# Loads issued over the course of the first attention, filler matmuls in the prologue, and moved memset and mask work, in a two-layer decoder

## The chip, the cores and the metric

The kernel runs on one core of a Trainium2 chip. The metric is device time in microseconds of one execution; the median of three runs is given, and beside it one profiled execution, whose trace is what the rows below come from. TensorE (PE) does matmuls, VectorE (DVE) reductions and elementwise work, ScalarE (ACT) activations, GpSimd (POOL) the rest of the elementwise work; SyncE (SP) issues most transfers.

## What is computed

Input x is 16 sequences of 128 tokens with 128 features, and there is a context of the same shape. Two pre-norm layers follow one another. Only the first two blocks matter for the change:

```python
x = x + attention(layernorm(x), Wq, Wk, Wv, Wout)        # 16 heads of 8 features, full softmax
x = x + attention(layernorm(x), ctx, ctx) @ w_out.T + b  # the same, keys and values are the context
x = x + butterfly_ffn(layernorm(x))   # W_exp, 9 butterfly stages, bias, gelu, 9 stages, W_con, bias
x = x + gated_linear_attention_with_decay(layernorm(x))
x = x + autocorrelation_attention(layernorm(x), ctx)
x = x + mixture_of_8_experts(layernorm(x))
```

The nine stages up and nine stages down of the butterfly are linear, so the kernel folds them into the two weight matrices (`f.up`, `f.down_w`) and, for the input bias, into a bias row, instead of applying them to tokens.

## The kernel before

Each engine runs a program of its own, written out by hand, and semaphores tie them together. `attention` (from line 199) holds the programs of both attention blocks and the feed-forward block; those of the second and third part are appended to each engine's program.

**Attention.** A loop of V = 32 turns, one for each of 16 sequences in the self attention and then in the cross attention. In turn i TensorE computes, for each of four groups of heads, raw scores in bf16 for the row maxima (`scores`, L691, 512 columns, two banks `bank_s`, so that the second pair of groups, `scores(s, 1)`, waits until VectorE has reduced the first pair), puts the negated maxima into the banks `bank_t` (`maxima`, L704, 16 matmuls with `ident_b`), adds the exact scores (`shifted_scores`, L710, 32 matmuls), and later multiplies probabilities with values (`values`, L730) and projects (`mix`). VectorE reduces the maxima (`maximum`, L554) and closes the softmax; ScalarE takes the exponentials (`exps`, L473), copies banks and normalises (`normalise`, L445); GpSimd spreads the keys of one sequence over four masked copies (`mask_keys`, L332), and in the same loop, from turn 2, does the folding: `fold(step)` runs 36 steps, one in each turn below 16 and two from turn 16 on, so step k < 14 belongs to turn k + 2; stage s of the up fold takes steps 2s and 2s + 1, and stage s of the down fold steps 18 + 2s and 19 + 2s. `fold_bias` runs in turns 3 to 7 and 11 to 14.

**Rounds.** Four sequences at a time get their transposed normalised input, keys, queries and values by `fill(r)` on TensorE (transposes at L667, projections at L675, values at L672) and `copy_round(r)` on ScalarE. Rounds 0 to 3 (input, keys, queries, values of the first four sequences) and round 4 (the input of the next four) come in the prologue before the loop.

**Prologue.** GpSimd: small memsets (L380 to L382), then `ident_b`, the bf16 identity (L384), then the inverse deviations (`inverse`). VectorE: statistics of x as it arrives, then a memset of the value slots `m.v` (L605, 128 x 4096), two strided memsets of ones (L609, L610), two small operations on the decay and the gate bias, and the first maxima. ScalarE: exponential and logarithm of the decay (L485, L487), `normalise` of four sequences, `copy_round` 0 to 3, where the value round waits for the memset, `normalise` of four more, round 4, and eight decay masks for the later linear attention (L499), with the load of the exponential's table ahead of them. TensorE: `fill(0)` to `fill(3)`, `scores(0, 0)`, `fill(4)`, `scores(0, 1)`, then `maxima(0)`, `scores(1, 0)` and the loop.

**Loads.** SP issues in one go, without a wait, x, the projection weights and small constants, `f.up`, the nine up stages (512 KB each), bias tables, the context `m.ctx` (1 MB), the spread context keys `m.k_ctx` (4 MB in one transfer, L286), the down weights, biases and the five weights of the linear attention. After that it waits for the bias fold (L294 on), and issues each of the nine down stages into `f.w` when its up stage has been used (L300). Nothing else is in SP's program before the end of the 32 turns.

`spin(core, pe, bank, n)` (L151) issues n matmuls 128x128 of `ident_b` with itself into a bank whose content nobody reads; before the change it is called only in the second part.

## Time and profile before

| | |
|---|---|
| median of 3 runs | 513.85 us (512.46 to 515.97) |
| profiled execution, its own time | 515.74 us |
| its span, first to last instruction | 513.9 us |
| mean granted TensorE clock | 0.94 |
| busy: TensorE, VectorE, ScalarE, GpSimd | 87%, 67%, 49%, 41% |
| moved by DMA | 35.66 MB |

Microseconds in the trace count from the span's start. In a timeline a row is: start, duration, engine, line and operation, output and inputs, number of merged instructions, and in brackets how long the engine had idled and what ended that. The granted clock is given as a share of 2.4 GHz.

### The profile page before, as it was taken

How to read it: one execution, taken by the hardware profiler on the slowest of the kernel's cores; microseconds unless marked ns; L12 is line 12 of the kernel's file. 1: busy time of each engine (PE TensorE's matmuls, PEld its weight loads, DVE VectorE, ACT ScalarE, POOL GpSimd, SP SyncE). 2: the span in 40 equal slices, each digit the busy share in tenths (PEclk: the TensorE clock that was granted, in tenths of full speed). 3: DMA queues.
4: the chain of work that ended last, by engine and by line, in shares of the span. 5: the costliest groups of instructions: out<-in, count | busy, mean ns of one | idle time of the engine just before them, and what ended most of it. 6: DMA issues, size and time to landing. Idle time of an engine off the chain costs nothing.

```text
span 513.9 us, 14230 instructions
## 1 busy us (share of the span) xinstructions
PE 447.0 (87%) x5924; PEld 359.4 (70%) x5924; DVE 345.8 (67%) x890; ACT 253.4 (49%) x545; POOL 213.1 (41%) x242
## 2 busy tenths in 40 slices
PE   2797999999999999999999999999895774999940
PEld 1466778888787767688888888897794653767620
DVE  5654677788878664477777777979875878553114
ACT  4664666766655643565666566545162000444520
POOL 3534675787994244125111101311241002757530
PEclk9798999999999999999999999999898785899985
DMA  7993024220000030012000000010070100234407
GB/s 217 376 365 108 3 49 161 82 87 4 3 3 3 3 95 14 2 34 68 1 3 1 1 2 3 1 42 1 2 247 33 57 2 11 60 107 132 124 26 246
DMA packets 26808, 35.66 MB, mean 69 GB/s; under 512 B 5293, under 2 KB 18809, under 8 KB 26489
## 3 DMA queue, kind: packets, MB, share of 16 engines
q1 hardware_dynamic: 23720, 30.48, 17.9%
q0 software_dynamic: 1280, 2.71, 2.0%
q10 hardware_dynamic: 1744, 1.58, 0.9%
q8 instruction: 47, 0.77, 0.6%
q14 instruction: 17, 0.13, 0.1%
HBM read 29.17 MB, written 5.58 MB: 68 GB/s over the span
## 4 chain that ended last, share of the span: by engine, by line
PE 72%; DVE 16%; issue 4%; ACT 3%; DMA 3%; POOL 1%; SPq 1%; DVEq 0%; POOLq 0%; ACTq 0%
PE bank L1424 9%; PE bank L704 6%; PE bank L710 5%; PE bank L730 5%; PE bank L2011 5%; PE bank L691 4%; PE bank L2003 3%; PE bank L1468 3%; PE bank L785 3%; PE bank L1455 3%; PE bank L1497 3%; PE bank L1487 3%; PE bank L773 2%; DVE at_nmax L554 2%; PE bank L1476 2%
## 5 line engine op out<-in xcount | busy, mean ns | idle before, releaser
L554 DVE TENSOR_REDUCE at_nmax<-bank 128x4 bf16<-128x512 f32 x128 | 82.1, 683 | 32.9 <-PE bank L691 32.9
L473 ACT ACTIVATE at_p<-bank 128x512 f32<-128x512 f32 x128 | 70.3, 605 | 41.2 <-PE bank L710 41.2
L1278 POOL TENSOR_TENSOR li_yT<-li_yT,li_inv 128x512 f32<-128x512 f32 x16 | 20.3, 1268 | 91.0 <-DVE li_inv L1119 91.0
L704 PE MATMUL bank<-ident_b,at_nmax 128*128 128x128 bf16 x512 | 41.0, 224 | 0.6 <-ACT at_p L473 0.4
L1839 POOL DMA_INDIRECT mo_rows<-mo_table,mo_src_row x20 | 23.2, 1158 | 43.1 <-DVE mo_dst_row L2182 38.2
L704 PEld LDWEIGHTS bank<-ident_b,at_nmax 128*128 128x128 bf16 x512 | 32.3, 100 | 10.0 <-ACT at_p L473 7.6
L730 PE MATMUL bank<-at_p,at_v 128*32 128x128 f32 x1024 | 34.8, 276 | 3.4 <-issue 2.9
L2011 PE MATMUL bank<-mo_w,mo_h 128*128 128x128 f32 (+1 forms) x192 | 32.7, 291 | 0.3
L730 PEld LDWEIGHTS bank<-at_p,at_v 128*32 128x32 f32 x1024 | 26.1, 109 | 7.7 <-issue 3.1
L2011 PEld LDWEIGHTS bank<-mo_w,mo_h 128*128 128x128 f32 (+1 forms) x192 | 22.8, 168 | 11.9 <-issue 6.9
L332 POOL TENSOR_TENSOR at_k_j<-at_kT,at_mask 128x512 f32<-128x512 f32 x16 | 16.6, 1039 | 33.0 <-PE bank L710 30.2
L154 PE MATMUL bank<-ident_b 128*128 128x128 bf16 x334 | 28.9, 251 | 0.0
L1890 ACT ACTIVATE mo_xT<-bank 128x384 f32<-128x384 f32 (+1 forms) x8 | 3.5, 438 | 50.1 <-PE bank L1993 50.1
L2191 DVE SCALAR_TENSOR_TENSOR mo_y<-bank,mo_rows,mo_gb 128x128 f32<-128x128 f32 (+1 forms) x24 | 7.3, 346 | 31.0 <-PE bank L2011 30.9
L1119 DVE RECIPROCAL li_inv<-li_den 128x256 f32<-128x256 f32 x16 | 27.9, 1745 | 0.0
L1106 DVE TENSOR_TENSOR li_am<-bank,li_mask 128x512 f32<-128x512 f32 x32 | 20.6, 686 | 10.2 <-PE bank L1468 10.1
L1907 ACT ACTIVATE mo_h<-bank,mo_b 128x308 f32<-128x308 f32 (+1 forms) x32 | 16.7, 522 | 20.3 <-PE bank L2003 20.2
L154 PEld LDWEIGHTS bank<-ident_b 128*128 128x128 bf16 x334 | 25.1, 115 | 1.3 <-issue 0.8
L1848 POOL DMA_INDIRECT mo_planes<-mo_y,mo_dst_row x20 | 19.6, 980 | 14.1 <-DVE mo_y L2191 9.5
L2003 PE MATMUL bank<-mo_xT,mo_w 128*128 128x308 f32 (+1 forms) x64 | 22.8, 460 | 0.0
L1424 PEld LDWEIGHTS bank<-li_nT,li_wg 128*128 128x128 f32 x128 | 16.8, 192 | 7.7 <-issue 7.7
L710 PE MATMUL bank<-at_q,at_k_j 32*128 32x128 f32 x512 | 21.9, 288 | 0.0
(286 smaller groups left out, 1172.6 us busy)
## 6 DMA issues: line engine op xcount, KB each, us to landing
fo_w<-in_up_stages SPq DMA_DIRECT2D x9, 512.0 KB, 9.0
fo_w<-in_down_stages SPq DMA_DIRECT2D x9, 512.0 KB, 5.0
at_k_ctx<-in_ctx_heads SPq DMA_DIRECT2D x1, 4096.0 KB, 21.3
mo_w<-in_L_ffn_W SPq DMA_DIRECT2D x16, 256.0 KB, 3.1
mo_planes<-mo_zeros SPq DMA_DIRECT2D x1, 2048.0 KB, 7.6
mo_table<-mo_n SPq DMA_DIRECT2D x1, 1088.0 KB, 4.0
x<-in_x SPq DMA_DIRECT2D x4, 256.0 KB, 3.4
au_ctx<-in_ctx SPq DMA_DIRECT2D x4, 256.0 KB, 3.4
```

What stands on the lines that cost most here:

```text
L154: pe.matmul(bank[:, 0:128], core.ident_b[:, :], core.ident_b[:, :], start=True, stop=True)
L473: act.activation(m.p[:, s % 2, J * g:J * g + J, :], bank_t[g][:, :].rearrange("p (j t) -> p j t", j=J), ACT.Exp, scale=scale).then_inc(exp ...
L554: dve.tensor_reduce(m.nmax[:, s % 2, J * g:J * g + J], bank_s[g % 2][:, :].rearrange("p (j t) -> p j t", j=J), AX.X, ALU.max, negate=True) ...
L704: pe.matmul(bank_t[g][:, j * T:(j + 1) * T], m.nmax[:, s % 2, h:h + 1].to_broadcast([T, T]), core.ident_b[:, :], start=(j == 0), stop=Fals ...
L710: mm = pe.matmul(bank_t[g][:, j * T:(j + 1) * T], keys(s, g)[:, j, :], queries(s, g), start=False, stop=(j == J - 1), skip_group_check=True)
L730: mm = pe.matmul(bank_o[32 * c:32 * c + 32, half * T:half * T + T], m.v[:, g % 2, s % Q, h, :], m.p[:, s % 2, h, :], start=(odd == 0), sto ...
L1106: dve.tensor_tensor(am[:, half * i:half * i + half, :], bank_a[i][:, :].rearrange("p (h t) -> p h t", h=half), m.mask[:, half * i:half * i ...
L1119: dve.reciprocal(inv[:, :, :], den[:, :, :]).then_inc(inv_done, 1)
L1424: mm = pe.matmul(bank[:, c * T:(c + 1) * T], w[:, c * 128:(c + 1) * 128], nT[:, :], start=True, stop=True)
L1839: pool.indirect_dma_start(out=rows[:, pair, tile, :], out_offset=None, in_=table, in_offset=bass.IndirectOffsetOnAxis(ap=src_row[:, pair, ...
L2003: pe.matmul(bank_up[c % 2][:, 0:width(e)], w1[:, e % 2, c * 128:(c + 1) * 128], xT[:, e // 2 % 2, columns(e)], start=True, stop=True).then ...
L2011: mm = pe.matmul(y_bank(tile)[at, 0:D], h[:, c, cols], w2[:, e % 2, c, :], start=(c == 0), stop=(c == CH6 - 1))
```

## The change

- **SP**: up stages 0 and 1 are issued as before; up stage s from 2 on is issued after the first half of up fold s - 2 (`folded` at 2s - 3). The 4 MB of context keys become four transfers of 1 MB behind up stages 2 to 5; the context comes behind up stage 6; the bias exchange and the down weights behind up stage 5; down stages 0 to 2 behind up stages 6 to 8, down stages 3 to 6 at once after that; the small biases, down stages 7 and 8 and the weights of the linear attention last. The wait for the context keys in `scores` counts four transfers.
- **TensorE**: waits for `ident_b`, then 40 filler matmuls, `fill(0)`, 10 fillers, `fill(1)` to `fill(3)`, 6 fillers, `scores(0, 0)`, 10 fillers, `scores(0, 1)`, 10 fillers, `fill(4)`.
- **GpSimd** clears the value slots after its third small memset and before `ident_b`; VectorE's memset goes.
- **ScalarE**: one exponential of 128x1 ahead of the first `normalise`; the eight decay masks are made two at a time in turns 2, 4, 6 and 8, after that turn's `copy_round` and `normalise`.

```diff
--- before.py
+++ after.py
@@ -133,6 +133,7 @@
         self.rden = sb("at_rden", [T, G * J])
         self.o = sb("at_o", [T, G * J, DH])
         self.mask = sb("at_mask", [D, J])
+        self.warm = sb("at_warm", [T, 1])
         self.neg_mean = sb("at_neg_mean", [T, B])
         self.shift = sb("at_shift", [T, B])
         self.w_out = [sb(f"at_w_out{i}", [D, D]) for i in range(2)]
@@ -189,8 +190,8 @@
         (x_in0, x_in1, x_in2, x_in3, ident_in, proj_in, mask_in, out_in, decay_in, lin_in, ctx_in, k_ctx_in, up_in,
          down_in, bias_in, small_in, made, zeroed) = self.at[:18]
         ends = [(x_in0, 16), (x_in1, 16), (x_in2, 16), (x_in3, 16), (ident_in, 16), (proj_in, 48), (mask_in, 16),
-                (out_in, 32), (decay_in, 16), (lin_in, 48), (ctx_in, 32), (k_ctx_in, 16), (up_in, 16), (down_in, 16),
-                (bias_in, 48), (small_in, 48), (made, 4), (zeroed, 3)]
+                (out_in, 32), (decay_in, 16), (lin_in, 48), (ctx_in, 32), (k_ctx_in, 16 * GROUPS), (up_in, 16), (down_in, 16),
+                (bias_in, 48), (small_in, 48), (made, 5), (zeroed, 2)]
         ends += [(s, 32) for s in self.stage_in]
         ends += [(self.at[k], n) for k, n in AT_ENDS]
         self.resumed = [Resumed(s, n) for s, n in ends]
@@ -274,32 +275,46 @@
         for dst, src in ((lin.gap, "c_gap"), (lin.tri, "c_tri"), (lin.gate_bias, "gate_bias_col")):
             sp.dma_start(dst[:, :], a[src]).then_inc(lin_in, 16)
         sp.dma_start(f.up[:, :], a["L0_ffn_W_exp"]).then_inc(up_in, 16)
-        for stage in range(STAGES):
+        def up_stage(stage):
             sp.dma_start(f.w[:, stage, :, :].rearrange("p o n -> p (o n)"),
                          a["up_stages"][stage].partition_broadcast(D)).then_inc(stage_in[stage], 16)
+
+        def down_stage(stage):
+            sp.wait_ge(folded, 2 * stage + 1)
+            sp.dma_start(f.w[:, stage, :, :].rearrange("p o n -> p (o n)"),
+                         a["down_stages"][stage].partition_broadcast(D)).then_inc(stage_in[stage], 16)
+
+        def context_keys(g):
+            cols = slice(Q * g * J * T, Q * (g + 1) * J * T)
+            sp.dma_start(m.k_ctx[:, :, :, :].rearrange("p b j t -> p (b j t)")[:, cols], a["ctx_heads"][:, cols])\
+                .then_inc(k_ctx_in, 16)
+
+        up_stage(0)
         sp.dma_start(f.bias_lo[:, :], a["L0_ffn_b_exp"].rearrange("(h l) -> h l", l=1 << LO)).then_inc(bias_in, 16)
         sp.dma_start(f.w_lo[:, :, :, :].rearrange("p s o n -> p (s o n)"), a["bias_lo_stages"]).then_inc(bias_in, 16)
         sp.dma_start(f.w_hi[:, :, :, :].rearrange("p s o n -> p (s o n)"), a["bias_hi_stages"]).then_inc(bias_in, 16)
         sp.dma_start(m.w_out[1][:, :], a["L0_xattn_w_outT"]).then_inc(out_in, 16)
         sp.dma_start(m.bias[:, :], a["L0_xattn_b_out"].partition_broadcast(T)).then_inc(ctx_in, 16)
-        sp.dma_start(m.ctx[:, :, :], a["ctx_1024"].rearrange("b t d -> t b d")).then_inc(ctx_in, 16)
-        sp.dma_start(m.k_ctx[:, :, :, :].rearrange("p b j t -> p (b j t)"), a["ctx_heads"]).then_inc(k_ctx_in, 16)
-        sp.dma_start(f.down_w[:, :], a["W_conT"]).then_inc(down_in, 16)
-        sp.dma_start(f.up_bias[:, :], a["up_bias_col"]).then_inc(small_in, 16)
-        for i, src in enumerate(("L0_ffn_b_con", "L0_ffn_down_bias")):
-            sp.dma_start(f.out_bias[:, i, :], a[src].partition_broadcast(T)).then_inc(small_in, 16)
-        for dst, src in ((lin.wq, "lin_WqT"), (lin.wk, "lin_WkT"), (lin.wv, "lin_WvT"), (lin.wg, "lin_WgT")):
-            sp.dma_start(dst[:, :], a[src]).then_inc(lin.loaded, 16)
-        sp.dma_start(lin.wo[:, :, :], a["lin_WoT"].rearrange("(c p) e -> p c e", p=128)).then_inc(lin.loaded, 16)
-        sp.wait_ge(bias_folded, 2 * LO)
-        sp.dma_start(f.scratch[0:H3].rearrange("(h l) -> h l", l=1 << LO), f.bias_lo[:, :]).then_inc(bias_out, 16)
-        sp.wait_ge(bias_out, 16)
-        sp.dma_start(f.bias_hi[:, :], f.scratch[0:H3].rearrange("(h l) -> l h", l=1 << LO),
-                     allow_slow_non_contiguous=True).then_inc(bias_back, 16)
-        for stage in range(STAGES):
-            sp.wait_ge(folded, 2 * stage + 1)
-            sp.dma_start(f.w[:, stage, :, :].rearrange("p o n -> p (o n)"),
-                         a["down_stages"][stage].partition_broadcast(D)).then_inc(stage_in[stage], 16)
+        up_stage(1)
+        for stage in range(2, STAGES):
+            sp.wait_ge(folded, 2 * stage - 3)
+            up_stage(stage)
+            if stage < 2 + GROUPS:
+                context_keys(stage - 2)
+            if stage == 6:
+                sp.dma_start(m.ctx[:, :, :], a["ctx_1024"].rearrange("b t d -> t b d")).then_inc(ctx_in, 16)
+            if stage == 5:
+                sp.wait_ge(bias_folded, 2 * LO)
+                sp.dma_start(f.scratch[0:H3].rearrange("(h l) -> h l", l=1 << LO), f.bias_lo[:, :])\
+                    .then_inc(bias_out, 16)
+                sp.dma_start(f.down_w[:, :], a["W_conT"]).then_inc(down_in, 16)
+                sp.wait_ge(bias_out, 16)
+                sp.dma_start(f.bias_hi[:, :], f.scratch[0:H3].rearrange("(h l) -> l h", l=1 << LO),
+                             allow_slow_non_contiguous=True).then_inc(bias_back, 16)
+            if stage >= 6:
+                down_stage(stage - 6)
+        for stage in range(3, 7):
+            down_stage(stage)
         sp.wait_ge(bias_folded, 2 * (LO + HI))
         sp.dma_start(f.scratch[H3:2 * H3].rearrange("(h l) -> l h", l=1 << LO), f.bias_hi[:, :],
                      allow_slow_non_contiguous=True)\
@@ -308,6 +323,14 @@
         sp.dma_start(f.bias_col[:, :], f.scratch[H3:2 * H3].rearrange("(c p) -> p c", p=128),
                      allow_slow_non_contiguous=True)\
             .then_inc(bias_back, 16)
+        sp.dma_start(f.up_bias[:, :], a["up_bias_col"]).then_inc(small_in, 16)
+        for i, src in enumerate(("L0_ffn_b_con", "L0_ffn_down_bias")):
+            sp.dma_start(f.out_bias[:, i, :], a[src].partition_broadcast(T)).then_inc(small_in, 16)
+        for stage in range(7, STAGES):
+            down_stage(stage)
+        for dst, src in ((lin.wq, "lin_WqT"), (lin.wk, "lin_WkT"), (lin.wv, "lin_WvT"), (lin.wg, "lin_WgT")):
+            sp.dma_start(dst[:, :], a[src]).then_inc(lin.loaded, 16)
+        sp.dma_start(lin.wo[:, :, :], a["lin_WoT"].rearrange("(c p) e -> p c e", p=128)).then_inc(lin.loaded, 16)
         sp.wait_ge(bias_back, 32)
         sp.wait_ge(folded, 4 * STAGES)
         sp.wait_ge(x_done, V)
@@ -380,9 +403,10 @@
         pool.memset(core.eps[:, :], EPS).then_inc(made, 1)
         pool.memset(core.neg_half[:, :], -0.5).then_inc(made, 1)
         pool.memset(core.ones[:, :], 1.0).then_inc(made, 1)
+        pool.memset(m.v[:, :, :, :, :], 0.0).then_inc(made, 1)
         pool.wait_ge(ident_in, 16)
         pool.tensor_copy(core.ident_b[:, :], core.ident[:, :]).then_inc(made, 1)
-        pool.wait_ge(made, 4)
+        pool.wait_ge(made, 5)
         inverse(0)
         inverse(1)
         residual(0)
@@ -453,7 +477,7 @@
                 act.activation(m.nT[:, :], bank[:, :], ACT.Copy).then_inc(copied, 1)
             elif kind == "v":
                 if g == 0:
-                    act.wait_ge(zeroed, 3)
+                    act.wait_ge(zeroed, 2)
                 if g >= 2:
                     act.wait_ge(pv_done, Q * (g - 1))
                 act.activation(value_slots(m.v[:, g % 2, :, :, :]),
@@ -485,6 +509,8 @@
         act.activation(lin.decay[:, :], lin.decay[:, :], ACT.Exp, scale=-1.0).then_inc(raised, 1)
         act.wait_ge(raised, 1)
         act.activation(lin.decay[:, :], lin.decay[:, :], ACT.Ln, bias=1.0).then_inc(raised, 1)
+        act.wait_ge(made, 2)
+        act.activation(m.warm[:, :], core.neg_half[:, 0:1], ACT.Exp)
         for s in range(Q):
             normalise(s)
         for r in range(Q):
@@ -493,11 +519,15 @@
             normalise(s)
         copy_round(Q)
         normalise(2 * Q)
-        act.wait_ge(decay_ready, 3)
-        act.wait_ge(lin_in, 48)
-        for h in range(H4):
-            act.activation(lin.mask[:, slot(h), :], lin.gap[:, :], ACT.Exp, scale=lin.decay[:, h:h + 1])\
-                .then_inc(raised, 1)
+
+        def decay_masks(first):
+            if first == 0:
+                act.wait_ge(decay_ready, 3)
+                act.wait_ge(lin_in, 48)
+            for h in (first, first + 1):
+                act.activation(lin.mask[:, slot(h), :], lin.gap[:, :], ACT.Exp, scale=lin.decay[:, h:h + 1])\
+                    .then_inc(raised, 1)
+
         def gelu(q, c):
             act.wait_ge(up_done, CH * q + c + 1)
             if q == 0 and c == 0:
@@ -515,6 +545,8 @@
                 copy_round(round_at[i])
             for s in norm_at.get(i, ()):
                 normalise(s)
+            if i % 2 == 0 and 2 <= i < 2 + H4:
+                decay_masks(i - 2)
             if i == V - 1:
                 act.wait_ge(down_turned, 1)
                 act.activation(f.down[:, :, :], bank_r[:, :].rearrange("p (c d) -> p c d", c=CH), ACT.Copy)\
@@ -602,8 +634,7 @@
             for b in range(Q * g, Q * g + Q):
                 dve.bn_stats(core.stats[:, b, :], core.x[:, b, :]).then_inc(stat, 1)
             vary(g)
-        dve.memset(m.v[:, :, :, :, :], 0.0).then_inc(zeroed, 1)
-        dve.wait_ge(zeroed, 1)
+        dve.wait_ge(made, 4)
         ones = m.v[:, :, :, :, :].rearrange("p s b h w -> p (s b h w)")\
             .rearrange("p (a k w) -> p a k w", k=4, w=16)
         dve.memset(ones[:, :, 0, DH:DH + 1], 1.0).then_inc(zeroed, 1)
@@ -684,7 +715,7 @@
                 if s < B:
                     pe.wait_ge(k_made, s + 1)
                 elif s == B:
-                    pe.wait_ge(k_ctx_in, 16)
+                    pe.wait_ge(k_ctx_in, 16 * GROUPS)
             if s or pair:
                 pe.wait_ge(maxed, G * s + 2 * pair)
             for g in (2 * pair, 2 * pair + 1):
@@ -788,15 +819,20 @@
                 mm.then_inc(down_done, 1)
 
         pe.wait_ge(ident_in, 16)
+        pe.wait_ge(made, 5)
+        spin(core, pe, bank_t[3], 40)
         fill(0)
         pe.wait_ge(proj_in, 48)
+        spin(core, pe, bank_t[3], 10)
         for r in range(1, Q):
             fill(r)
+        spin(core, pe, bank_t[3], 6)
         scores(0, 0)
+        spin(core, pe, bank_t[3], 10)
+        scores(0, 1)
+        spin(core, pe, bank_t[3], 10)
         fill(Q)
-        scores(0, 1)
         pe.wait_ge(copied, Q)
-        pe.wait_ge(made, 4)
         maxima(0, range(G))
         scores(1, 0)
         for i in range(V):
```

## Rows read from the trace of the kernel before

**Rows 1.** The page: busy share of TensorE, and its slices for granted clock and DMA.

```profile
PE 447.0 (87%) x5924; PEld 359.4 (70%) x5924; DVE 345.8 (67%) x890; ACT 253.4 (49%) x545; POOL 213.1 (41%) x242
...
PEclk9798999999999999999999999999898785899985
DMA  7993024220000030012000000010070100234407
```

**Rows 2.** The page: chain that ended last, by engine.

```profile
PE 72%; DVE 16%; issue 4%; ACT 3%; DMA 3%; POOL 1%; SPq 1%; DVEq 0%; POOLq 0%; ACTq 0%
```

**Rows 3.** Timeline of the prologue, all engines, 0 to 25 us.

```profile
0.81 0.20 POOL L382 MEMSET ones<- 128x128 f32 x1
...
4.33 0.29 POOL L384 CAST ident_b<-ident 128x128 bf16<-128x128 f32 x1 [3.32 <-DMA ident<-in_c_ident]
...
5.57 0.21 ACT L487 ACTIVATE li_decay<-li_decay 128x8 f32<-128x8 f32 x1
...
7.60 1.65 ACT L445 ACTIVATE at_n<-x,at_shift,rstd 128x128 f32<-128x128 f32 x4 [1.82 <-POOL at_shift L324]
...
9.39 1.09 PE L667 MATMUL bank<-ident,at_n 128*128 128x128 f32 x4 [9.39 <-ACT at_n L445]
...
11.25 2.05 PE L675 MATMUL bank<-at_nT,at_wk 128*128 128x512 f32 x2 [0.78 <-ACT at_nT L453]
...
12.72 3.47 DVE L605 MEMSET at_v<- 128x4096 f32 x1 [0.80 <-issue]
...
15.84 0.40 PE L691 MATMUL bank<-at_k_j,at_q 32*128 32x512 bf16 x2
...
16.63 0.60 ACT L459 ACTIVATE at_v<-bank 128x512 f32<-128x512 f32 x1 [0.99 <-DVE at_v L610]
...
20.46 2.06 PE L704 MATMUL bank<-ident_b,at_nmax 128*128 128x128 bf16 x16
...
21.02 1.28 ACT L499 ACT_TABLE_LOAD   x1
...
22.32 2.44 ACT L499 ACTIVATE li_mask<-li_gap,li_decay 128x128 f32<-128x128 f32 x8
...
22.46 2.30 PE L710 MATMUL bank<-at_q,at_k_j 32*128 32x128 f32 x32
...
24.79 2.07 ACT L473 ACTIVATE at_p<-bank 128x512 f32<-128x512 f32 x4
```

**Rows 4.** Timeline of TensorE in turns 0 to 5.

```profile
26.66 1.08 PE L675 MATMUL bank<-at_nT,at_wk 128*128 128x512 f32 x2
...
39.22 1.28 PE L710 MATMUL bank<-at_q,at_k_j 32*128 32x128 f32 x32
...
44.24 0.42 PE L730 MATMUL bank<-at_p,at_v 128*32 128x128 f32 x8 [2.94 <-issue]
...
48.35 1.60 PE L710 MATMUL bank<-at_q,at_k_j 32*128 32x128 f32 x32
...
53.84 1.28 PE L710 MATMUL bank<-at_q,at_k_j 32*128 32x128 f32 x32
```

**Rows 5.** Windows of 41.3 to 49 us: busy of each engine (count), granted clock, DMA share, GB/s.

```profile
41.30:44.20 2.90, 0.00 (x0) 0.00 (x0) 0.00 (x0) 0.69 (x2) 2.90 (x4) 1.00 0.80 289
...
45.50:49.00 3.50, 3.50 (x34) 3.24 (x35) 1.83 (x6) 1.42 (x3) 0.00 (x0) 0.52 0.05 13
```

**Rows 6.** The page: DMA queue of instructions, and the issue of the context keys.

```profile
q8 instruction: 47, 0.77, 0.6%
...
at_k_ctx<-in_ctx_heads SPq DMA_DIRECT2D x1, 4096.0 KB, 21.3
```

**Rows 7.** Groups of GpSimd, shapes kept apart: its largest memset; busy us, mean ns.

```profile
L979 POOL MEMSET au_bias_k<- 128x512 f32 x1 | 0.5, 527 | 0.0
```

**Rows 8.** Timeline of ScalarE in two undisturbed turns of the loop.

```profile
60.21 1.57 ACT L473 ACTIVATE at_p<-bank 128x512 f32<-128x512 f32 x3 [0.78 <-PE bank L710]
...
65.42 1.57 ACT L473 ACTIVATE at_p<-bank 128x512 f32<-128x512 f32 x3 [0.78 <-PE bank L710]
```

## The prediction

> **What bounds the kernel now.** I read the chain that ended last first: 72% of the span is TensorE work [rows 2], and TensorE is busy 87% of it [rows 1]. So a microsecond is won where TensorE waits, or where it runs at the lower of its two clock levels. The slices of the page show where that lies in the part that the change touches: the first slice has TensorE nearly idle, slices 2 and 4 have a mean granted clock of 0.7 and 0.8, and the DMA digits 7 9 9 3 say that the transfers are crowded into the first 45 us [rows 1]. Two stretches follow from that.
>
> The prologue, up to the first exponentials at 24.79 us [rows 3]. VectorE's memset (12.72 to 16.19) stands ahead of the first maxima, whose scores are there at 16.24 at the latest; it also holds the value copy to 16.63, behind which come the four normalisations, `fill(4)` and, in TensorE's order, `scores(0, 1)`. The matmuls are slow: the key projection takes 2.05 us where the same shape takes 1.08 later [rows 3, 4], the 32 matmuls of L710 take 2.30 us where 1.28 is usual [rows 3, 4]. And the table load (21.02) with the eight masks (22.32 to 24.76) ends just as the exponentials begin [rows 3].
>
> The stall in turn 3. L710 starts at 39.22 for turn 3 and at 48.35 for turn 4: 9.13 us, where undisturbed turns lie 5.21 apart (two starts of the exponentials, 60.21 and 65.42) [rows 4, 8]. TensorE stands still for 2.94 us in the middle of a burst of 32 value matmuls, at 44.24 eight of them are still to come, released by nothing that the profile knows ("issue") [rows 4]. No semaphore is waited for inside that burst, so an operand can't be the reason; its instructions are. In those 2.9 us the DMA engines are busy 0.80 [rows 5]. Then the clock is 0.52 from 45.5 to 49 [rows 5]. The instruction queue carried 47 packets in 0.77 MB [rows 6], 16.4 KB each, so every such packet is a piece of the program which TensorE, with 2 x 5924 of the instructions [rows 1], needs most of.
>
> Beside these sentences, the Trainium skill (Runtime: NRT & Kernel Launch, Instruction fetch mechanics) says that the program is streamed in 16 KiB blocks, which fits the packet size, and that crossing a block is mostly hidden, which speaks against a stall of 2.94 us from this cause. By that rule the stall has another reason and stays; that is the second rival below.
>
> **The prologue after the change, step by step.** GpSimd's memset of 4096 columns: its memset of 512 takes 0.527 [rows 7], eight of them 4.2 us; VectorE's own takes 3.47 for all [rows 3]. I take 3.5, because a 128-column one takes 0.20 and a 512 one 0.53 [rows 3, 7], so some 0.09 us is fixed and 0.85 ns per column remain. It starts at 1.01, when L382 is done, ends at 4.5 (5.2 at the upper bound), then `ident_b` takes 0.29: 4.85 (5.5). GpSimd's next work, `inverse(0)`, releases the first normalisation at 7.60 [rows 3], 2.1 us after even the later end, and waits for VectorE's statistics in any case, so I put the memset at nothing there; were it to push `inverse(0)`, every microsecond would be one on the path.
>
> The 40 fillers start at 4.9. Sixteen matmuls of the same shape take 2.06 us in the slow prologue [rows 3], 0.129 each: 5.2 us for 40. At the usual speed the same kind would take about half. They end at 10.1 if the clock stays low, at about 9.3 if it rises on the way; `fill(0)` can start at 9.39, with the inputs ready at 9.25 [rows 3]. I take 9.5, a loss of 0.1, bounds 0 and 0.9 (1.5 with the slow memset).
>
> From there I take the higher clock level: before, TensorE's first work was at 9.39 and it waited again and again [rows 3]; now it works from 4.9, 4.5 us earlier, and fillers stand in most of its waits. `fill(0)` then takes half of its 1.09, 0.55, and ends at 10.05; copy 0.6 (as L459's 0.60) with 0.1 at each end: 10.8; keys 1.08: 11.9; copy 0.65; `mask_keys(0)` on GpSimd about 1.2 with hand-over: 13.8. Queries and values are done on TensorE by then (11.9 + 2 x 1.0 = 13.9), then 6 fillers, 0.4: the first scores at 14.2 instead of 15.84. The rest of the path is VectorE: two maxima at 0.65 each start 0.45 after the scores, 14.65 to 15.95; `scores(0, 1)`, 0.45; two more maxima to 17.7. Before, `fill(4)` came between; now it lies beside: the value copy, free of the memset, is at about 14.3, four normalisations take 1.65 to 16.1, the 10 + 10 fillers 1.3 lie in TensorE's wait for VectorE, `fill(4)` ends at 17.3. Last `maxima` group 0.3, `scores(1, 0)` 0.45: L710 starts at 18.6 instead of 22.46, and takes 1.28 instead of 2.30: the exponentials start at 19.9 instead of 24.79. Gain 4.9.
>
> Masks. Their block of 3.74 us (21.02 to 24.76) leaves; it lay beside `fill`, `maxima` and L710, and with these done at 19.9 it would have been the late one, so removing it is what makes the 4.9 whole. In the loop two masks take 2.44 / 4 = 0.61. ScalarE waits 0.78 for L710 before each turn's exponentials [rows 8], and the masks stand there: hidden with 0.17 to spare. Cost 0; if that cover is gone, 4 x 0.2 = 0.8. The early exponential of 128x1 costs one table load, 1.28 [rows 3], after the logarithm ends at 5.78; it is done by 7.3, and the normalisation waits until 7.60: 0. The Trainium skill (ScalarE: Activation LUTs, What ACT_TABLE_LOAD costs) puts 1.38 us of drain on top of the load. Rows 3 show 21.02 + 1.28 = 22.30 and the first mask at 22.32, so no such drain. By the page the early load would end at 5.8 + 2.66 = 8.5, the path would be 0.9 us longer, and the sum 505.9.
>
> **The loads.** What SP now waits for: `folded` at 2s - 3 comes in turn 2s - 2, its stage is used in turn 2s + 2, four turns or 20.8 us later. A burst of 1.5 MB at the pace of the context keys (4 MB in 21.3 us [rows 6]) takes 8 us. The context (turn 10, used in 14) and the keys (last part turn 8, used by `scores(16, 0)` in 14) have as much. Down stages 2 to 6 and up 8, 3 MB in turn 14, take 16 us; the first is used in turn 20. The tightest is the bias exchange: issued in turn 8 behind 1.5 MB, used in turn 11, 15.6 us for 8 + some 4. If that were late, GpSimd would stand at the bias fold, with `mask_keys` behind it and then TensorE's scores; bound 3 us. All these waits are SP's, and nothing else is queued behind them. I take 0. POOL's own queue and ScalarE's carry no transfer here.
>
> **The stall.** With the bursts short and 10 us apart, I take it as gone: 9.13 - 5.21 = 3.92 for turn 3, and 53.84 - 48.35 = 5.49 less 5.21 = 0.28 for the slow start of the next [rows 4], together 4.2. Bounds 0 and 4.2. What is late next is only the normal pace.
>
> **Sum.** 515.74 (the profiled execution, span 513.9 and 1.8 around it) - 4.9 - 4.2 = 506.6. The median of the runs shown is 1.9 lower: 504.7. Part of the spread of those runs (512.46 to 515.97) may be that stall being shorter, so I say 505.0.
>
> **Rivals.**
> 1. The fillers don't bring the clock up in time. For: sixteen matmuls from 20.46 on and the 32 after them were slow with TensorE at work [rows 3]. Against: between 16.24 and `fill(4)` the code's order left TensorE idle, and now that time is shorter and filled. Then `fill(0)` starts at 10.1, fillers cost 0.13 each; the first scores are 0.7 later than before (16.6), the memset is still gone (maxima 17.0 to 18.3, scores 0.6, maxima 18.9 to 20.2), L710 starts at 21.3 and takes 2.3: 23.6, gain 1.2. 515.74 - 1.2 - 4.2 - 1.9 = 508.4.
> 2. The stall stays, or moves: packets of the program get behind one of the new bursts, or DMA wasn't the cause. For: it is one occurrence, and the new bursts fill the DMA engines as well while they last. Against: it came only after more than 30 us of crowding (digits 9 9 3) [rows 1], and no new burst before turn 14 lasts over 8 us by my price. 515.74 - 4.9 - 1.9 = 508.9.
> 3. Slower: an instruction packet is caught behind each burst. Its place is the seven even turns 2 to 14, its price 4.2 each. From three such stalls on (12.6 against 4.2 + 4.9) the change loses: 517; with all seven it is 505 + 29 = 534. Against: TensorE needs a new packet of 16.4 KB about once a turn, and the crowding of the first three slices [rows 1] delayed only one of them visibly.
> 4. No change: 1 and 2 together, 512.7.
> 5. More is won (GpSimd's and VectorE's own hold-ups shrink, the following turns, too): 501.5.
>
> **How the numbers follow.** Forecast 0.55, rival 1 0.14, rival 2 0.17, rival 3 0.03, rival 4 0.05, rival 5 0.06. The forecast's own spread is 503 to 507.5 (filler loss 0.9, masks 0.8, noise 1.5). The range 501.5 to 510.5 holds it with rivals 1 and 2, and leaves out 3, 4 and part of 5. A measurement of this kernel tells about 1% from no change, 5.1 us, so faster means under 508.7. That cuts rivals 1 and 2 about in half: faster 0.55 + 0.06 + 0.16 = 0.77, same 0.15 + 0.05 = 0.20, slower 0.03.
>
> **What would show it.** In the changed profile: GpSimd's memset about 3.5 us; fillers from 4.9 to about 9.5; the key projection near 1.1 us; the first exponentials at 19 to 20.5; no "issue" idle of over 1 us on TensorE before 60 us; L710 starts 5.2 apart from turn 3 on; ScalarE still waiting for L710 after the masks. Wrong if L675 takes 2 us, if a gap of about 3 us lies in some burst up to 130 us, if GpSimd idles on a fold's transfer, or if the first exponentials are early and later turns give it back.

## The result, and the profile after

The changed kernel takes 507.17 us (505.49 to 508.65, 4 runs), the kernel before beside it 513.15 us (511.73 to 515.97, 4 runs): ratio 0.9879, 95% interval 0.9838 to 0.9919. In a later series it was 0.9861 (0.9822 to 0.9901). So it is 1.2 to 1.4% faster. Forecast were 505.0 us within 501.5 to 510.5. The profiled execution of the changed kernel is its slowest, 508.65 us with a span of 506.9.

The page after, the lines that answer to [rows 1] and [rows 2]:

```profile
PE 448.9 (89%) x6000; PEld 362.8 (72%) x6000; DVE 342.4 (68%) x889; ACT 253.5 (50%) x546; POOL 216.7 (43%) x243
...
PEclk9999999999999999999999999998997985799995
DMA  7115347752000030040000000010242000234417
...
PE 72%; DVE 17%; issue 4%; ACT 3%; DMA 3%; POOL 1%; SPq 0%; DVEq 0%; POOLq 0%; ACTq 0%
```

The clock is at 9 through the whole first part where it had a 7 and an 8, and the DMA work that was crowded into slices 1 to 3 is now spread over slices 1 to 10.

The prologue, in the timeline of the changed kernel (lines have moved: L667 is now L698, L675 L706, L691 L722, L710 L741, L473 L497, L154 L155):

```profile
0.95 3.51 POOL L406 MEMSET at_v<- 128x4096 f32 x1
...
4.89 4.42 PE L155 MATMUL bank<-ident_b 128*128 128x128 bf16 x40 [4.89 <-POOL ident_b L408]
...
6.27 1.28 ACT L513 ACT_TABLE_LOAD   x1
...
7.56 0.20 ACT L513 ACTIVATE at_warm<-neg_half 128x1 f32<-128x1 f32 x1
...
9.45 1.11 PE L698 MATMUL bank<-ident,at_n 128*128 128x128 f32 x4
...
11.25 1.12 PE L706 MATMUL bank<-at_nT,at_wk 128*128 128x512 f32 x2
...
14.16 0.60 ACT L483 ACTIVATE at_v<-bank 128x512 f32<-128x512 f32 x1 [0.29 <-PE bank L703]
...
14.39 0.40 PE L722 MATMUL bank<-at_k_j,at_q 32*128 32x512 bf16 x2
...
18.52 1.27 PE L741 MATMUL bank<-at_q,at_k_j 32*128 32x128 f32 x32
...
19.83 2.06 ACT L497 ACTIVATE at_p<-bank 128x512 f32<-128x512 f32 x4 [1.14 <-PE bank L741]
```

A `...` stands for rows left out, here and below. Against [rows 3], the value copy comes at 14.16 instead of 16.63 and the first exponentials at 19.83 instead of 24.79: 4.96 us.

The loop, turns 3 to 5, and the small gap that is left:

```profile
34.33 1.28 PE L741 MATMUL bank<-at_q,at_k_j 32*128 32x128 f32 x32
...
34.64 0.68 ACT L528 ACTIVATE li_mask<-li_gap,li_decay 128x128 f32<-128x128 f32 x2
...
35.52 1.57 ACT L497 ACTIVATE at_p<-bank 128x512 f32<-128x512 f32 x3 [0.20 <-PE bank L741]
...
39.04 1.28 PE L741 MATMUL bank<-at_q,at_k_j 32*128 32x128 f32 x32
...
44.22 1.28 PE L741 MATMUL bank<-at_q,at_k_j 32*128 32x128 f32 x32
...
86.26 0.64 PE L761 MATMUL bank<-at_p,at_v 128*32 128x128 f32 x14 [0.39 <-issue]
```

The two masks take 0.68 and leave ScalarE 0.20 of its wait. Turn 5 starts at 44.22 instead of 53.84 [rows 4]: 9.6 us ahead. That is the forecast's 9.1 and a little more. The more is this: the forecast took 5.21 us as the pace of turn 3 without a stop, and it is 4.71 here (34.33 to 39.04). But the span is only 7.0 shorter. A gap of 0.39 us takes a part of the lead, and most of the rest goes in the last part, which the change doesn't touch: VectorE's first operation on the router's result and its first on an expert's output, in the kernel before (first two rows) and after, with first and last start:

```profile
L2064 DVE TENSOR_TENSOR mo_p<-bank,ro_br x1: 292/292/292, 391.8 to 391.8; 128x128 f32<-128x128 f32 x1
...
L2191 DVE SCALAR_TENSOR_TENSOR mo_y<-bank,mo_rows,mo_gb x24: 331/347/357, 447.8 to 495.4; 128x128 f32<-128x128 f32 x16, 52x128 f32<-52x128 f32 x8
```

```profile
L2100 DVE TENSOR_TENSOR mo_p<-bank,ro_br x1: 292/292/292, 382.6 to 382.6; 128x128 f32<-128x128 f32 x1
...
L2227 DVE SCALAR_TENSOR_TENSOR mo_y<-bank,mo_rows,mo_gb x24: 332/346/358, 440.4 to 488.0; 128x128 f32<-128x128 f32 x16, 52x128 f32<-52x128 f32 x8
```

The lead is 9.2 us at the first pair (391.8 - 382.6) and 7.4 at the second (447.8 - 440.4). In windows of the two traces the last stretch at the lower clock level (1.2 GHz) ahead of the experts lasts 20.3 us after and 17.0 before:

```profile
424.50:441.50 17.00, 9.81 (x104) 8.01 (x104) 13.99 (x34) 1.36 (x4) 7.35 (x6) 0.50 0.09 20
```

```profile
416.70:437.00 20.30, 14.28 (x132) 11.44 (x133) 15.83 (x37) 2.78 (x7) 10.85 (x9) 0.50 0.10 27
```

The lower level doesn't last longer in all, though. Over the whole stretch from the first of those rows to the second the mean granted clock is 0.73 in both kernels. It lies elsewhere: the last low stretch holds 14.28 us of matmuls after and 9.81 before, and over the whole stretch TensorE is busy 1.3 us longer (windows, before and after):

```profile
391.80:447.80 56.00, 35.80 (x438) 28.18 (x439) 44.29 (x136) 6.01 (x13) 14.52 (x14) 0.73 0.10 33
```

```profile
382.60:440.40 57.80, 37.12 (x438) 28.93 (x438) 44.28 (x135) 5.98 (x13) 14.54 (x14) 0.73 0.10 32
```

### The profile page after: what moved, and what is told of

It reads as the page before. It is cut to its first block, busy times and chain, and to the rows that moved or that the text cites. A ratio compares the mean times of both kernels' runs of the same rounds, so it can differ in the third digit from the quotient of the medians.

```text
span 506.9 us, 14385 instructions
## 1 busy us (share of the span) xinstructions
PE 448.9 (89%) x6000; PEld 362.8 (72%) x6000; DVE 342.4 (68%) x889; ACT 253.5 (50%) x546; POOL 216.7 (43%) x243
## 4 chain that ended last, share of the span: by engine, by line
PE 72%; DVE 17%; issue 4%; ACT 3%; DMA 3%; POOL 1%; SPq 0%; DVEq 0%; POOLq 0%; ACTq 0%
PE bank L1460 9%; PE bank L735 6%; PE bank L761 5%; PE bank L2047 5%; PE bank L741 5%; PE bank L722 4%; PE bank L2039 4%; PE bank L1504 3%; PE bank L816 3%; PE bank L1491 3%; PE bank L1533 3%; DVE at_nmax L586 3%; PE bank L1523 3%; PE bank L804 2%; DVE mo_reached L2141 2%
## 5 line engine op out<-in xcount | busy, mean ns | idle before, releaser
L497 ACT ACTIVATE at_p<-bank 128x512 f32<-128x512 f32 x128 | 70.3, 605 | 39.1 <-PE bank L741 39.1
L1314 POOL TENSOR_TENSOR li_yT<-li_yT,li_inv 128x512 f32<-128x512 f32 x16 | 20.3, 1270 | 90.9 <-DVE li_inv L1155 90.9
L155 PE MATMUL bank<-ident_b 128*128 128x128 bf16 x410 | 35.7, 253 | 4.9 <-POOL ident_b L408 4.9
L735 PE MATMUL bank<-ident_b,at_nmax 128*128 128x128 bf16 x512 | 39.5, 220 | 0.2 <-DVE at_nmax L586 0.2
L155 PEld LDWEIGHTS bank<-ident_b 128*128 128x128 bf16 x410 | 31.7, 117 | 6.3 <-DMA ident<-in_c_ident 4.9
L2047 PE MATMUL bank<-mo_w,mo_h 128*128 128x128 f32 (+1 forms) x192 | 33.8, 298 | 0.3
L1943 ACT ACTIVATE mo_h<-bank,mo_b 128x308 f32<-128x308 f32 (+1 forms) x32 | 16.7, 522 | 22.5 <-PE bank L2039 22.4
L1142 DVE TENSOR_TENSOR li_am<-bank,li_mask 128x512 f32<-128x512 f32 x32 | 20.6, 686 | 10.6 <-PE bank L1504 10.5
L2039 PE MATMUL bank<-mo_xT,mo_w 128*128 128x308 f32 (+1 forms) x64 | 23.9, 479 | 0.0
L383 POOL TENSOR_TENSOR fo_part<-fo_w,fo_down_w 128x1024 f32<-128x1024 f32 x9 | 21.3, 2363 | 0.6
```

The costliest lines, as they stand in the source:

```text
L155: pe.matmul(bank[:, 0:128], core.ident_b[:, :], core.ident_b[:, :], start=True, stop=True)
L383: pool.tensor_tensor(f.part[:, :, :], f.w[:, stage, :, :], over(row[:, :], 2), ALU.mult)\
L497: act.activation(m.p[:, s % 2, J * g:J * g + J, :], bank_t[g][:, :].rearrange("p (j t) -> p j t", j=J), ACT.Exp, scale=scale).then_inc(exp ...
L735: pe.matmul(bank_t[g][:, j * T:(j + 1) * T], m.nmax[:, s % 2, h:h + 1].to_broadcast([T, T]), core.ident_b[:, :], start=(j == 0), stop=Fals ...
L2039: pe.matmul(bank_up[c % 2][:, 0:width(e)], w1[:, e % 2, c * 128:(c + 1) * 128], xT[:, e // 2 % 2, columns(e)], start=True, stop=True).then ...
L2047: mm = pe.matmul(y_bank(tile)[at, 0:D], h[:, c, cols], w2[:, e % 2, c, :], start=(c == 0), stop=(c == CH6 - 1))
```

## The experiments

Twelve runs in three series of their own; each ratio is against the kernel before in the same series (its medians there: 513.77, 512.67 and 514.97; 513.15 for the first row), so kernels of different series are compared by ratio. The first exponentials are those of the one profiled execution.

| kernel | first exponentials, us | median, us | ratio (95% interval) |
|---|---|---|---|
| changed | 19.83 | 507.17 | 0.9879 (0.9838 to 0.9919) |
| loads_only | 24.27 | 514.26 | 1.0008 (0.9975 to 1.0042) |
| prologue_only | 19.32 | 507.99 | 0.9883 (0.9842 to 0.9924) |
| no_fillers | 23.49 | 512.35 | 0.9975 (0.9943 to 1.0007) |
| fillers_only | 24.81 | 514.19 | 0.9997 (0.9970 to 1.0025) |
| masks_in_prologue | 20.98 | 508.14 | 0.9896 (0.9835 to 0.9957) |
| memset_on_vector | 23.38 | 511.65 | 0.9973 (0.9940 to 1.0005) |
| fill_before_scores | 20.90 | 508.98 | 0.9922 (0.9890 to 0.9953) |
| keys_in_one_burst | 19.41 | 508.04 | 0.9899 (0.9820 to 0.9979) |
| loads_by_turn | 19.33 | 507.29 | 0.9878 (0.9836 to 0.9919) |
| by_turn_early_fillers | 19.48 | 506.68 | 0.9854 (0.9818 to 0.9890) |
| after_again (the changed kernel) | 19.39 | 507.12 | 0.9861 (0.9822 to 0.9901) |
| before_again (the kernel before) | 24.36 | 510.36, one run | |

### The loads by themselves, and everything but the loads

loads_only is the kernel before with SP's new program and the wait for four transfers:

```diff
-        for stage in range(STAGES):
-            sp.dma_start(f.w[:, stage, ...], a["up_stages"][stage]...)
...
-        sp.dma_start(m.k_ctx[...], a["ctx_heads"]).then_inc(k_ctx_in, 16)
+        for stage in range(2, STAGES):
+            sp.wait_ge(folded, 2 * stage - 3)
+            up_stage(stage)
...
```

> The kernel before with the new order of SP's loads alone. Theory (the stall is an instruction packet held up by crowded transfers): the gap of 2.94 us in turn 3 is gone, first exponentials stay at about 24.8 us, time 3 to 4.2 us below before (about 509.5). Rival (the stall has another cause): a gap of about 3 us stays in the first turns, time within 1 us of before.

The big gap is gone from its profile, and yet it is no faster: 1.0008, and the interval ends at -0.25%, 1.3 us. In its profile TensorE has smaller gaps under the new bursts instead, 0.2 us at 88.7 and 0.45 at 108.0. A gain of 4.2 us in the median is excluded.

prologue_only is the changed kernel with the old SP program, the reverse:

> The changed kernel with the old order of loads. Theory: first exponentials at about 19.8 us as in the changed kernel, but a gap of 2 to 4 us on TensorE between 30 and 45 us, because the transfers still crowd until then; with 76 more matmuls ahead the gap stands at another place of the program. Time 4.9 us below before, about 508.5. Rival (the stall hangs on the place in the program or on the pace of the prologue, not on the transfers): no gap, time about 504.5 to 507.

```diff
-        for stage in range(2, STAGES):
-            sp.wait_ge(folded, 2 * stage - 3)
-            up_stage(stage)
...
+        sp.dma_start(m.k_ctx[...], a["ctx_heads"]).then_inc(k_ctx_in, 16)
...
-                    pe.wait_ge(k_ctx_in, 16 * GROUPS)
+                    pe.wait_ge(k_ctx_in, 16)
```

Its ratio, 0.9883, is the changed kernel's 0.9879. It has one gap, 0.8 us long, at 46 us, where the theory wanted 2 to 4. So the prologue gives what the change as a whole gives, and the loads nothing that can be measured; the intervals are some 2 us wide to each side.

A second profile of both kernels:

> The kernel before, a second profile. Theory (the stall comes from crowding by the old order and is there in most executions): a gap of 1 to 4 us on TensorE at a block's end between 30 and 50 us. Rival (the first profile was an unlucky one): no gap there, first block ends passed without a stop.

It fell to the rival. TensorE goes through turns 2 and 3 without a stop (L710 starts 5.21 and 4.71 apart), although the DMA engines are as busy as in the first profile, whose share is 0.82 from 26 to 41 us and 0.80 from 41 to 44 (windows):

```profile
33.54 1.28 PE L710 MATMUL bank<-at_q,at_k_j 32*128 32x128 f32 x32
...
38.75 1.28 PE L710 MATMUL bank<-at_q,at_k_j 32*128 32x128 f32 x32
...
43.46 1.28 PE L710 MATMUL bank<-at_q,at_k_j 32*128 32x128 f32 x32
```

```profile
26.00:41.00 15.00, 14.05 (x264) 10.72 (x264) 9.09 (x18) 9.27 (x20) 5.17 (x4) 1.00 0.81 321
41.00:44.00 3.00, 3.00 (x47) 2.53 (x47) 1.92 (x5) 2.36 (x6) 2.92 (x5) 1.00 0.84 305
```

That execution took 510.36 us, 5.4 less than the one on which the prediction was built (515.74). It also prices the stall: turn 3 took 9.13 us with it and 4.71 without, the next turn 5.49 and 5.17 (43.46 to 48.63), together 4.7 us.

> The changed kernel, a second profile and more rounds. Theory (the new bursts, above all the 3 MB in turn 14, delay packets as well): gaps of 0.5 to 2 us at block ends between 80 and 125 us, time 1.1 to 1.3% below before. Rival (the new order is free of them): no gap, time 1.5 to 1.9% below before.

The changed kernel's second profile has the gaps that the theory wanted, with nothing that a semaphore explains:

```profile
98.38 0.50 PE L741 MATMUL bank<-at_q,at_k_ctx 32*128 32x128 f32 x6 [0.40 <-issue]
...
105.12 0.41 PE L761 MATMUL bank<-at_p,at_v 128*32 128x128 f32 x3 [0.98 <-issue]
```

### What the gaps are

Their place in the program says it. Count TensorE's matmuls and weight loads from the start to a gap, by the windows of each trace (PE count + PEld count): 679 in the kernel before, 682 and 930 in fillers_only, 1178 in prologue_only, 2408 and 3150 in loads_only, 2656 and 3644 in no_fillers, 2663 in the changed kernel, 3157 and 3405 in after_again and in memset_on_vector, 3405 in masks_in_prologue, 3898 in fill_before_scores, 3898 and 4144 in keys_in_one_burst. The rows of the kernel before, of fillers_only (two), of prologue_only and of fill_before_scores:

```profile
0.00:43.00 43.00, 26.94 (x339) 18.69 (x340) 24.52 (x72) 24.73 (x50) 19.65 (x32) 0.92 0.87 306
```

```profile
0.00:37.90 37.90, 26.90 (x341) 19.96 (x341) 22.05 (x66) 22.17 (x45) 16.41 (x29) 0.91 0.91 322
0.00:45.80 45.80, 34.09 (x465) 26.05 (x465) 26.95 (x78) 26.58 (x54) 21.11 (x34) 0.93 0.85 299
```

```profile
0.00:46.00 46.00, 37.78 (x589) 29.41 (x589) 28.12 (x87) 29.98 (x61) 29.15 (x40) 1.00 0.85 298
```

```profile
0.00:118.60 118.60, 109.11 (x1949) 86.59 (x1949) 81.65 (x231) 77.70 (x161) 81.69 (x97) 1.00 0.47 151
```

Every one is, within 6, 680 plus a multiple of 247.5 (1178 - 930 = 248; 3405 - 3157 = 248; 3898 - 680 = 13 x 247.5), whatever the time and whatever line stands there: matmuls of values, scores, maxima and projections all were hit. fillers_only is the telling one: 76 fillers more ahead, and the first gap stays at the 680th instruction, which is now another line. The Trainium skill (Runtime: NRT & Kernel Launch, Instruction fetch mechanics) has blocks of 256 instructions, which with some eight other instructions in a block is this spacing. That crossing a block is mostly hidden agrees too: the queue carried 47 packets [rows 6], and up to 135 us a profile shows none, one or two such gaps.

And a packet of the instruction queue comes shortly ahead of the gap's end. DMA of the kernel before from 41.3 to 44.3 us, and of the changed kernel from 80 to 85.1:

```profile
DMA packets 675, 0.86 MB, mean 287 GB/s; under 512 B 56, under 2 KB 330, under 8 KB 674
...
q8 instruction: 1, 0.02, 1.9%
```

```profile
DMA packets 415, 1.06 MB, mean 208 GB/s; under 512 B 32, under 2 KB 32, under 8 KB 414
...
q8 instruction: 1, 0.02, 1.2%
```

Packet by packet, the first lies from 41.98 to 42.90 us, inside the gap, and TensorE goes on at 44.24, 1.34 us after its end. The second lies from 84.05 to 85.01, ahead of the gap (85.87 to 86.26), and TensorE goes on 1.25 us after its end. Of these gaps, 18 with the one in loads_by_turn below, 13 end 1.2 to 1.6 us after the end of such a packet, and one 2.0. The other four (at the 3405th instruction in three kernels, and the one in loads_by_turn) end 3.5 to 4.1 us after the last packet, so that a late packet doesn't explain them.

Whether a given block end stops TensorE changes from one execution to the next: the same program with the same transfers had 2.94 us of standstill once and none the other time. Longer bursts don't make it sure either:

> The changed kernel with the four transfers of context keys in one burst behind up stage 5 in turn 8, 4.5 MB and some 13 us instead of bursts of 1.5 MB. Nothing needs them before turn 14. Theory (a packet of the program gets late when transfers crowd longer than the lead of the fetch): a gap of 1 to 4 us on TensorE between 60 and 78 us and 1 to 4 us above the changed kernel. Rival (only the number of bytes in the first turns matters, or the cause is elsewhere): no gap, no difference.

```diff
-            if stage < 2 + GROUPS:
-                context_keys(stage - 2)
+            if stage == 5:
+                for g in range(GROUPS):
+                    context_keys(g)
```

4.5 MB at once (turn 8) left no gap between 60 and 78 us, so the theory is wrong for this execution. Gaps at block ends came at 120 (0.75 us) and 127 (0.3). A wait of 1.7 us at 95 is none of them: the matmuls wait for VectorE's maxima there, at the 3056th instruction. The median, 508.04, is not to be told from the changed kernel's.

### Smaller pieces

loads_by_turn cuts the later loads to 0.5 MB each, with waits on `pv_done` and `x_done`, which count turns:

```diff
+        for t in (5, 6, 7):
+            early(t)
+            context_keys(t - 4)
...
+        for t in (12, 13):
+            early(t)
+            down_stage(t - 12)
...
```

> The changed kernel with its later loads cut to pieces of 0.5 MB and handed out by turns of the attention loop, one or two pieces to a turn, never more than 0.5 MB at a time (context keys in eight pieces in turns 4 to 11, context in two, up stages in turns 1 to 11, down stages one to a turn from 12 to 20). Theory (a packet of TensorE's program is asked for when the block before it is entered, starts 0.2 to 1.4 us later when the DMA engines are quiet and 3 to 7 us later when they are crowded for 4 us or more, and TensorE stands still at a block's end if it is late): every packet up to 130 us starts within 2.5 us, no gap of over 0.3 us at a block's end, no clock fall before 180 us, time 0.5 to 2.5 us below the changed kernel (about 505.5). Rival (such gaps come by chance at any load): gaps as in the changed kernel, no difference.

Wrong on the main point. One gap of 1.4 us stayed, at the 3157th instruction, and this one is odd: DMA from 97.5 to 99.4 us is empty, and the last packet of the program had ended at 95.2, 2.7 us before the gap, so here no transfer held a packet up.

```profile
99.33 0.50 PE L776 MATMUL bank<-at_q,at_k_ctx 32*128 32x128 f32 x6 [1.40 <-issue]
```

```profile
DMA packets 0, 0.00 MB, mean 0 GB/s; under 512 B 0, under 2 KB 0, under 8 KB 0
```

The ratio, 0.9878, is not better than after_again's 0.9861 in the same series: no gain, as the rival said. So crowding isn't the whole cause of such gaps; what else delays a block end stays open. Nor is it shown that crowding is a cause at all: the kernel before passed its 680th instruction once without a stop, with its DMA engines 0.81 busy over the 15 us before.

### What the prologue's gain is made of

> The changed kernel without any of the 76 filler matmuls. Theory (the fillers bring the clock up and are worth most of the prologue's gain): key projection about 2.05 us, first exponentials at 22 to 23.6 us instead of 19.83, time 2.5 to 3.7 us above the changed kernel. Rival (dropping the memset from VectorE and the masks from ScalarE is what counts): first exponentials at about 20.5, time within 1 us of the changed kernel.

```diff
-        spin(core, pe, bank_t[3], 40)
...
-        spin(core, pe, bank_t[3], 10)
```

The theory holds: the key projection takes 2.05 us, L741 2.29, the first exponentials come at 23.49, 3.7 late, and nearly all of the gain is gone (0.9975). By the two ratios that is 4.9 us, above the theory's 3.7, with intervals of some 2 us.

> The kernel before with the 76 filler matmuls alone (old loads, memset on VectorE, masks in the prologue, old order of the scores). Theory: the key projection takes about 1.1 us, but VectorE's memset still holds the value copy and the masks end late, so that the first exponentials come at 22.5 to 23.5 us instead of 24.79; the gap stays, shifted by 152 instructions to an earlier place of the program. Time 1 to 2.5 us below before. Rival (the fillers alone give the prologue's whole gain): exponentials at about 20 us, time 4.9 below before.

```diff
+        pe.wait_ge(made, 4)
+        spin(core, pe, bank_t[3], 40)
         fill(0)
...
```

Less than the theory: nothing. The key projection is fast (1.13 us), but VectorE's memset still runs from 12.73 to 16.20 and holds the value copy and with it the normalisations, for which TensorE waits 3.39 us (to 18.91); after that wait the clock is at its lower level. Windows:

```profile
12.00:18.00 6.00, 3.53 (x38) 2.60 (x36) 4.91 (x7) 2.48 (x6) 3.40 (x5) 1.00 0.97 360
18.00:24.80 6.80, 5.89 (x58) 4.37 (x58) 2.58 (x4) 5.47 (x14) 3.64 (x5) 0.50 1.00 381
```

The first exponentials come at 24.81. The 32 matmuls of L710 (22.48, 2.30 us long) and ScalarE's masks (to 24.77) end at the same moment, so this run doesn't say which of the two would have held them alone.

> The changed kernel with the memset of the value slots back on VectorE (3.47 us from about 11.5 to 15.0). Theory: the first maxima start at about 15.3 instead of 14.83 and the value copy at 15.3 instead of 14.16, first exponentials 0.5 to 1.2 us later than 19.83; GpSimd's identity and thus the fillers are at most 0.1 us earlier. Time 0.5 to 1.2 above the changed kernel. Rival (GpSimd's memset costs as much elsewhere): no difference or a gain.

```diff
-        pool.memset(m.v[:, :, :, :, :], 0.0).then_inc(made, 1)
...
+        dve.memset(m.v[:, :, :, :, :], 0.0).then_inc(zeroed, 1)
+        dve.wait_ge(zeroed, 1)
```

Three times as much as the upper end: 23.38. The memset started at 12.84, after 0.80 us of idle time that nothing explains (as in [rows 3]), not at 11.5, and ended at 16.3. TensorE waited for the maxima 2.98 us, so that the second pair of scores was 1.75 us late (17.92 against 16.17). Behind that wait the clock was 0.52 from 19 to 22.5, and the rest of the 3.55 us came there:

```profile
12.84 3.47 DVE L636 MEMSET at_v<- 128x4096 f32 x1 [0.80 <-issue]
...
17.92 0.40 PE L722 MATMUL bank<-at_k_j,at_q 32*128 32x512 bf16 x2 [2.98 <-DVE at_nmax L585]
```

```profile
19.00:22.50 3.50, 3.48 (x35) 3.24 (x36) 0.83 (x3) 0.98 (x2) 3.39 (x4) 0.52 0.02 5
```

> The changed kernel with the eight masks back in the prologue, behind the fifth round and ahead of the first exponentials. Theory: ScalarE is free at 18.7 us in the changed kernel, masks take 2.44 to 21.1, first exponentials at 21.2 instead of 19.83, so 1.3 us above the changed kernel. Rival (they hide behind another wait): exponentials at 19.8 to 20.1, no difference.

```diff
+        for h in range(H4):
+            act.activation(lin.mask[:, slot(h), :], lin.gap[:, :], ACT.Exp, scale=lin.decay[:, h:h + 1])\
+                .then_inc(raised, 1)
...
-            if i % 2 == 0 and 2 <= i < 2 + H4:
-                decay_masks(i - 2)
```

As the theory says: the masks run from 18.64 and the exponentials start at 20.98, 1.2 to 1.6 late. The ratios (0.9896 against 0.9879 and 0.9861) point the same way, inside their intervals.

> The changed kernel with the fifth round ahead of the second pair of scores, as before. Theory: the transposes wait for the normalisation that ends at 16.3 us, so that the second pair of scores starts at about 17.2 instead of 16.17, first exponentials 0.7 to 1.1 us later, time the same amount above the changed kernel. Rival: VectorE's maxima are covered by the fifth round anyway, no difference.

```diff
         scores(0, 0)
         spin(core, pe, bank_t[3], 10)
-        scores(0, 1)
+        fill(Q)
         spin(core, pe, bank_t[3], 10)
-        fill(Q)
+        scores(0, 1)
```

Also as the theory says: the second pair of scores starts at 17.46 instead of 16.17, the exponentials at 20.90, 1.1 late; the ratio is 0.9922, higher than the changed kernel's by 0.4 to 0.6%, inside the intervals.

> As loads_by_turn, and TensorE's first fillers (84 of them, on a tile of constants of their own) start at about 1.1 us instead of 4.9, ahead of the identity's arrival. Theory: the clock is up before fill(0), which takes 0.5 us instead of 1.1, first exponentials 0.5 to 0.7 us earlier (about 19.2), time that much below loads_by_turn. Rival (the fillers run out before 9.4 us and the clock falls again, or they end late): first exponentials at 19.8 or later.

```diff
+        pool.memset(m.fill_b[:, :], 0.5).then_inc(made, 1)
         pool.memset(core.ones[:, :], 1.0).then_inc(made, 1)
...
+        pe.wait_ge(made, 3)
+        for _ in range(84):
+            pe.matmul(bank_t[3][:, 0:128], m.fill_b[:, :], m.fill_b[:, :], start=True, stop=True)
         pe.wait_ge(ident_in, 16)
-        pe.wait_ge(made, 5)
-        spin(core, pe, bank_t[3], 40)
+        pe.wait_ge(made, 6)
         fill(0)
```

```profile
1.06 6.64 PE L860 MATMUL bank<-at_fill_b 128*128 128x128 bf16 x84 [1.06 <-POOL at_fill_b L441]
...
9.59 0.63 PE L735 MATMUL bank<-ident,at_n 128*128 128x128 f32 x4 [1.89 <-ACT at_n L506]
```

Neither: the fillers ended at 7.70, 1.89 us early, as the rival had it, but `fill(0)` was still fast. It took 0.63, where loads_by_turn has 0.66 with fillers from 4.91 on, so there was nothing left to gain. Exponentials at 19.48, against 19.33 in loads_by_turn. Its ratio of 0.9854 overlaps those of after_again and loads_by_turn; no version here is shown to beat the changed kernel.

## Why the prediction was right, and where it was wrong

**Prologue: its sum right, one term wrong.** GpSimd's memset 3.51 us (said 3.5). Fillers 4.89 to 9.31 (said 4.9 to between 9.3 and 10.1), `fill(0)` at 9.45 (9.5). Key projection 1.12 (1.08), first scores 14.39 (14.2), L710's successor 18.52 (18.6), exponentials 19.83 (19.9). The 4.9 us came as 4.96, and again between the second profiles, 24.36 - 19.39 = 4.97. The wrong term is `fill(0)`: 0.55 said, 1.11 measured (0.66 in after_again). Its four matmuls still ran at the slow pace, like the forty fillers ahead of it, 0.11 us each; the ten fillers behind it were faster, 0.78 for all. The granted clock doesn't show this step, it reads 1.00 from 4.9 us on in both profiles.

**What the parts owe each other: not in the prediction.** It summed parts along one path. The runs show that fillers alone give nothing and that the change without them, or with the memset back on VectorE, loses 3.6 us of the 4.96. Without them that is slow matmuls in most of the prologue (key projection 2.05, L741 2.29); with the memset back it is 1.75 us of waiting and 1.8 at the lower clock level behind it. The prediction had the memset's price only in the wait for it.

**Masks and table load: right, by a hair.** Two masks 0.68 instead of 0.61, ScalarE's wait 0.20 (0.17 said). The early exponential ended at 7.76, not 7.3, since the logarithm ended at 6.25 and not at 5.78, and the normalisation started at 7.75 instead of 7.60. No drain followed the table load (6.27 + 1.28 = 7.55, next start 7.56), so the trace goes against the rule of the Trainium skill (ScalarE: Activation LUTs, What ACT_TABLE_LOAD costs) here too.

**Loads' deadlines: right.** In the view of waits GpSimd waits for no load in turns 0 to 31 of the attention. SP waited 6.3 and 10.5 us for the two halves of the bias exchange.

**The stall: wrong.** This is the step that failed: "With the bursts short and 10 us apart, I take it as gone ... together 4.2". What it was is right as far as the runs show: the end of a block of the program, passed 1.3 us after a packet of instructions landed. That the old order of loads made it late isn't shown. Its size in that one execution was even 4.7 us, since turn 3 takes 4.71 us without it and not 5.21. The error is that a stall of one execution was subtracted as though every execution had it. The second profile of the kernel before has none, and loads_only bounds the worth of the new order at 1.3 us at most. The second rival had it ("the stall stays, or moves"): 508.9. The forecast was 2.2 us low, mostly because of it. The sum also took 1.9 us off for the median of the runs, although the profiled execution lay above that median in part because of this stall: the two terms overlap. The hint was in the prediction, and I gave it 0.3 us.

**What moved the sum back.** Taking the measured parts, 515.74 was a slow execution of the kernel before; its median of 513.15 less the prologue's 4.96 is 508.2, and 507.17 was measured. The remaining 1.0 us is within the intervals, and no run gives it to a cause. In the profiles the lead of 9.6 us shrank by a gap at 86 us and by 1.8 us in the router and experts, where the lower clock level fell on more of TensorE's work without lasting longer (0.73 on average in both); whether that is chance is open: from the first of those two rows to the second it took 56.0 us before, 56.3 in before_again (386.2 to 442.5), 57.8 in the changed kernel and 56.7 in after_again (383.5 to 440.2).

## What to carry to other kernels

Before a stall of a few us is subtracted, look whether a second execution has it: a spread of the runs as large as the stall is the sign that it comes and goes. A gap inside a burst with no semaphore, at steps of some 248 matmuls and weight loads in the program, stands at the end of a block of the program; other work stands there when instructions are added ahead of it, and thinning the loads didn't reliably remove it. Where TensorE's clock is at stake, fillers and the removal of the waits that they must bridge have to be tried together: either alone gained nearly nothing here, and together 5 us.

## What the hardware showed that I had not expected

- Gaps of 0.2 to 2.9 us at block ends of TensorE's program, in the first 135 us of 12 of the 14 profiles, most of them in or shortly after heavy transfers, and once (99.33 us in loads_by_turn) with no transfer running.
- The same kernel with the same order of loads: 515.74 us with such a gap and 510.36 us without.
- VectorE's memset of 4096 columns started 0.80 us after VectorE was free in each of the five profiles that have it there (the kernel before twice, loads_only, fillers_only, memset_on_vector), while two memsets of 64 columns in the changed kernel's same place started without a gap.
- Forty filler matmuls at the slow pace took 4.42 us, 0.11 each, where the mixed row of sixteen had 0.129.
